# A second stretch of early upper products per tile, and the last stores and reloads issued by ScalarE

## What was changed

A second stretch of upper products, of up to 12 blocks, is put between the fifth and the sixth batch of tiles 12 to 48. It has its own buffer, its own load, its own place in the order of the two PSUM slots, and its own three sums on VectorE. The schedule at the top is recomputed: before, 35 stretches at tile ends held 440 of the 1225 upper products and 785 came behind the loop, in 53 pieces; after, 35 stretches at tile ends hold 317, 36 in the middle hold 328, and 580 come behind the loop, in 51 pieces. The jobs that get shorter are those of row tiles 2 to 28. The stores of the output and the reloads of x1 in the second dense layer, both DMA issues, move from GpSimd to ScalarE, among its square roots.

```diff
-SLEN = 20
-EARLY, DONE_TO = {}, [t_ + 1 for t_ in range(NT)]
-for t_ in range(12, NT - 2):
-    room = min(SLEN, (HI - 1 - t_) * ND3 // TN - 3)
-    r_ = max(range(2, 34), key=lambda r: (min(room, t_ - DONE_TO[r]), -r))
-    n_ = min(room, t_ - DONE_TO[r_])
-    if n_ >= 5:
-        EARLY[t_] = (r_, DONE_TO[r_], DONE_TO[r_] + n_)
-        DONE_TO[r_] += n_
-EARLY_TILES = sorted(EARLY)
+SLEN = {"end": 20, "mid": 12}
+STRETCH, DONE_TO = {"end": {}, "mid": {}}, [t_ + 1 for t_ in range(NT)]
+for t_ in range(12, NT - 1):
+    for kind_ in ("end", "mid"):
+        room = min(SLEN[kind_], (HI - 1 - t_) * ND3 // TN - 3) if kind_ == "end" else SLEN[kind_]
+        r_ = max(range(2, 34), key=lambda r: (min(room, t_ - DONE_TO[r]), -r))
+        n_ = min(room, t_ - DONE_TO[r_])
+        if n_ >= 5:
+            STRETCH[kind_][t_] = (r_, DONE_TO[r_], DONE_TO[r_] + n_)
+            DONE_TO[r_] += n_
+STRETCHES = {kind_: sorted(STRETCH[kind_]) for kind_ in STRETCH}
...
             SEQ["turned", t_ + 1] = len(SEQ)
-    if t_ in EARLY:
-        SEQ["early", t_] = len(SEQ)
+        if j_ == 4 and t_ in STRETCH["mid"]:
+            SEQ["mid", t_] = len(SEQ)
+    if t_ in STRETCH["end"]:
+        SEQ["end", t_] = len(SEQ)
 
...
+        held_mid = carve([P, SLEN["mid"], TN], BF16)
...
 
-        def early_counts(n):
+        def held(kind, n):
+            if kind == "mid":
+                return held_mid[:, 0:n, :]
             flat = hs0.rearrange("p t f -> p (t f)")
...
-            def load_early(t):
-                r, h0, h1 = EARLY[t]
-                e = EARLY_TILES.index(t)
+            def load_stretch(kind, t):
+                r, h0, h1 = STRETCH[kind][t]
+                e = STRETCHES[kind].index(t)
                 if e >= 1:
-                    sp.wait_ge(s("pb"), seq("early", EARLY_TILES[e - 1]) + 1)
+                    sp.wait_ge(s("pb"), seq(kind, STRETCHES[kind][e - 1]) + 1)
                 sp.wait_ge(s("at_stored"), 32 * (r + 1))
-                sp.dma_start(early_counts(h1 - h0).rearrange("p h d -> p (h d)"), counts[r][:, h0 * TN:h1 * TN]).then_inc(s("ld_early"), 16)
+                sp.dma_start(held(kind, h1 - h0).rearrange("p h d -> p (h d)"), counts[r][:, h0 * TN:h1 * TN]).then_inc(s("ld_" + kind), 16)
...
-                if t in EARLY:
-                    load_early(t)
+                for kind in ("mid", "end"):
+                    if t in STRETCH[kind]:
+                        load_stretch(kind, t)
...
 
-            def load_x1(t):
-                if t >= 3:
-                    pool.wait_ge(s("x1_used"), t - 2)
-                pool.dma_start(xt[0:TN, t % 3, :], x1d[t * TN:(t + 1) * TN]).then_inc(s("ld_x1%d" % (t % 3)), 16)
-
-            def store_out(t):
-                pool.wait_ge(s("o_ready"), t + 1)
-                pool.dma_start(out[t * TN:(t + 1) * TN], yo[0:TN, t % 4, :]).then_inc(s("out%d" % (t % 4)), 16)
-
-            pool.wait_ge(s("x1_stored"), 16 * NT)
-            for t in range(3):
-                load_x1(t)
-            for t in range(NT):
-                store_out(t)
-                if t + 3 < NT:
-                    load_x1(t + 3)
-            for j in range(4):
-                pool.wait_ge(s("out%d" % j), 16 * len(range(j, NT, 4)))
-
         def act_shared(act):
...
 
+            def pass_on(kind, t):
+                act.wait_ge(s("ev"), seq(kind, t))
+                act.wait_ge(s("read_" + kind), STRETCHES[kind].index(t) + 1)
+                act.nop().then_inc(s("ev"), 1)
+
             def self_in(t):
...
                 act.activation(hs[k][0:TN, t, D:2 * D], tmp[0:TN, n % 2, :], ACT.Copy).then_inc(s("h1"), 1)
+
+            def load_x1(t):
+                if t >= 3:
+                    act.wait_ge(s("x1_used"), t - 2)
+                act.dma_start(xt[0:TN, t % 3, :], x1d[t * TN:(t + 1) * TN]).then_inc(s("ld_x1%d" % (t % 3)), 16)
+
+            def store_out(t):
+                act.wait_ge(s("o_ready"), t + 1)
+                act.dma_start(out[t * TN:(t + 1) * TN], yo[0:TN, t % 4, :]).then_inc(s("out%d" % (t % 4)), 16)
 
...
                     types(t + 1)
-                    for j in range(4, BT - 1):
-                        batch(t, j)
+                    batch(t, 4)
+                    if t in STRETCH["mid"]:
+                        pass_on("mid", t)
+                    batch(t, 5)
                     node_t(t)
-                    batch(t, BT - 1)
+                    batch(t, 6)
                     node_a(0, t)
...
                 node_b(1, t)
+            act.wait_ge(s("x1_stored"), 16 * NT)
+            for t in range(3):
+                load_x1(t)
             for t in range(NT):
                 act.wait_ge(s("var2"), t + 1)
                 act.activation(rstd[0:TN, t:t + 1], mv[0:TN, t, 1:2], ACT.Sqrt, bias=epst[0:TN, 0:1]).then_inc(s("rs2"), 1)
+                if t >= 1:
+                    store_out(t - 1)
+                if t >= 1 and t + 2 < NT:
+                    load_x1(t + 2)
+            store_out(NT - 1)
+            for j in range(4):
+                act.wait_ge(s("out%d" % j), 16 * len(range(j, NT, 4)))
 
...
-            def early(t):
-                r_, h0, h1 = EARLY[t]
-                n = seq("early", t)
+            def stretch(kind, t):
+                r_, h0, h1 = STRETCH[kind][t]
+                n = seq(kind, t)
                 b_ = before(n)
-                held = early_counts(h1 - h0)
-                pe.wait_ge(s("ld_early"), 16 * (EARLY_TILES.index(t) + 1))
+                at = held(kind, h1 - h0)
+                pe.wait_ge(s("ld_" + kind), 16 * (STRETCHES[kind].index(t) + 1))
                 pe.wait_ge(s("hs_ready"), t)
                 for h in range(h0, h1):
-                    r = pe.matmul(b_[0:TN, 0:ND3], held[0:TN, h - h0, :], hs0[0:TN, h, :], start=(h == h0), stop=(h == h1 - 1))
+                    r = pe.matmul(b_[0:TN, 0:ND3], at[0:TN, h - h0, :], hs0[0:TN, h, :], start=(h == h0), stop=(h == h1 - 1))
...
                     types(t + 1)
-                    for j in range(4, BT - 1):
-                        batch(t, j)
+                    batch(t, 4)
+                    if t in STRETCH["mid"]:
+                        stretch("mid", t)
+                    batch(t, 5)
                     x1_in(t)
-                    batch(t, BT - 1)
+                    batch(t, 6)
                     x1_node(t)
-                    if t in EARLY:
-                        early(t)
+                    if t in STRETCH["end"]:
+                        stretch("end", t)
 
...
-            def early_sum(t):
-                r_ = EARLY[t][0]
-                b_ = slot(seq("early", t))
-                v.wait_ge(s("pb"), seq("early", t) + 1)
+            def stretch_sum(kind, t):
+                r_ = STRETCH[kind][t][0]
+                b_ = slot(seq(kind, t))
+                v.wait_ge(s("pb"), seq(kind, t) + 1)
                 a, n_ = acc[0:TN, r_, :], norm[0:TN, r_:r_ + 1]
                 link(v.scalar_tensor_tensor(a, b_[0:TN, 0:D], n_, a, ALU.mult, ALU.add))
                 link(v.scalar_tensor_tensor(a, b_[0:TN, D:2 * D], n_, a, ALU.mult, ALU.add))
-                v.scalar_tensor_tensor(a, b_[0:TN, 2 * D:ND3], n_, a, ALU.mult, ALU.add).then_inc(s("early_read"), 1)
+                v.scalar_tensor_tensor(a, b_[0:TN, 2 * D:ND3], n_, a, ALU.mult, ALU.add).then_inc(s("read_" + kind), 1)
...
                     row_sum(t - 1)
-                    for j in range(5, BT):
-                        batch(t, j)
+                    batch(t, 5)
+                    if t in STRETCH["mid"]:
+                        stretch_sum("mid", t)
+                    batch(t, 6)
                 else:
```

More of the change, by code:

```diff
@@ L682, in act_fast @@
                     act.activation(hot[:, n % RING, :], hotb[:, c, :], ACT.Copy, scale=wexp[:, c:c + 1]).then_inc(s("wm"), 1)
-                if t - 1 in EARLY:
-                    act.wait_ge(s("early_read"), EARLY_TILES.index(t - 1) + 1)
-                    act.nop().then_inc(s("ev"), 1)
+                if t - 1 in STRETCH["end"]:
+                    pass_on("end", t - 1)
                 if t + 1 < NT:
@@ L1263, in dve_fast @@
                 weights(t)
-                if t - 1 in EARLY:
-                    early_sum(t - 1)
+                if t - 1 in STRETCH["end"]:
+                    stretch_sum("end", t - 1)
                 if more:
```

## The computation

```python
def _L0_gnn_ref(h, emb_rel, loop_weight, attn_fc_w, attn_fc2_w, src, dst, etype):
    Ws, Wd, Wr = jnp.split(attn_fc_w, 3, axis=1)
    hs = h[src]
    a = hs @ Ws.T + h[dst] @ Wd.T + emb_rel[etype] @ Wr.T
    e = jax.nn.leaky_relu((a @ attn_fc2_w.T)[:, 0], 0.01)
    w = jnp.exp(e - segment_max(e, dst)[dst])
    alpha = w / segment_sum(w, dst)[dst]
    agg = segment_sum(alpha[:, None] * hs, dst)
    agg = jnp.where(deg[:, None] > 0, agg, h)
    return agg + h @ loop_weight

def _layer(h, e_h, src, dst, iso_mask, norm, W_r, W_sl, W_el):
    self_msg = jnp.where(iso_mask[:, None], h @ W_el, h @ W_sl)
    msg = (e_h + h[src]) @ W_r
    agg = segment_sum(msg, dst)
    return rrelu(agg * norm + self_msg)

x = _layernorm(x + _L0_gnn_ref(x, ...))
x = _layernorm(x + two_layers(x, ...))   # _layer twice, with e_h = rel_embed[edge_type]
```

## Baseline

| | before |
|---|---|
| median of 3 runs | 2781.97 us (2781.02 to 2782.77) |
| the profiled execution | 2786.6 us, span 2784.7 us |
| TensorE matmuls busy | 2159.4 us (78%), 16208 instructions |
| VectorE busy | 2045.8 us (73%), 4582 instructions |
| ScalarE busy | 1226.1 us (44%), 3215 instructions |
| GpSimd busy | 1646.5 us (59%), 1772 instructions |
| mean granted TensorE clock | 0.907 of full speed |
| DMA | 463.51 MB, mean 166 GB/s |

### Profiler output for the unedited kernel

The page is one execution under the profiler, slowest core; times in us unless marked ns, Lnnn a source line. Parts: engine busy times, 40 slices in busy tenths (PEclk is TensorE's granted clock), DMA queues, the critical chain, the costliest instruction groups (busy, mean ns, idle before and its releaser), DMA issues. The chain is left out here.

```text
span 2784.7 us, 45435 instructions
## 1 busy us (share of the span) xinstructions
PE 2159.4 (78%) x16208; PEld 1814.4 (65%) x16208; DVE 2045.8 (73%) x4582; ACT 1226.1 (44%) x3215; POOL 1646.5 (59%) x1772
## 2 busy tenths in 40 slices
PE   1367666667676777788788788888887999999997
PEld 0256555556566666576576577667666876888886
DVE  5879998888897898798798798888887456333332
ACT  1255665456455555455555555655645223000000
POOL 6767777777777777777777777777774000111110
PEclk9988887888888988889899899898989999999999
DMA  8545555455554555555555555555554454666664
GB/s 219 157 131 156 172 164 149 148 161 160 170 166 145 168 169 146 176 164 154 177 162 160 174 163 169 169 165 172 158 151 150 118 156 141 211 213 213 212 214 135
DMA packets 174832, 463.51 MB, mean 166 GB/s; under 512 B 87436, under 2 KB 102384, under 8 KB 154777
## 3 DMA queue, kind: packets, MB, share of 16 engines
q1 hardware_dynamic: 116050, 339.10, 36.2%
q0 software_dynamic: 56800, 120.58, 18.1%
q10 hardware_dynamic: 1752, 0.86, 0.2%
HBM read 362.54 MB, written 97.84 MB: 165 GB/s over the span
## 5 line engine op out<-in xcount | busy, mean ns | idle before, releaser
L553 POOL DMA_INDIRECT arena<-rows,srcw x1617 | 1543.5, 955 | 517.9 <-issue 491.9
L1108 DVE TENSOR_TENSOR arena<-bank,idx 128x2000 bf16<-128x2000 bf16 (+3 forms) x700 | 560.8, 854 | 18.8 <-PE pair L800 15.6
L800 PE MATMUL pair<-arena 128*128 128x250 bf16 x2500 | 350.6, 288 | 280.3 <-DVE arena L1108 225.2
L945 PE MATMUL pair<-arena 125*125 125x384 bf16 x3285 | 551.4, 326 | 1.6 <-DVE arena L1309 1.6
L594 ACT ACTIVATE arena<-pair 99x264 f32<-99x264 f32 (+2 forms) x410 | 279.5, 713 | 588.2 <-PE pair L800 467.1
L945 PEld LDWEIGHTS pair<-arena 125*125 125x125 bf16 x3285 | 447.4, 136 | 103.3 <-issue 8.4
L870 PE MATMUL bank<-arena 128*125 128x130 f32 x3300 | 492.6, 321 | 0.0
L682 ACT ACTIVATE arena<-arena,wexp 128x128 f32<-128x128 bf16 x1650 | 489.8, 389 | 1.6
L870 PEld LDWEIGHTS bank<-arena 128*125 128x125 f32 x3300 | 485.5, 229 | 0.1
L800 PEld LDWEIGHTS pair<-arena 128*128 128x128 bf16 x2500 | 240.8, 103 | 360.6 <-DVE arena L1108 295.0
L564 POOL DMA_DIRECT2D out_dram<-arena x50 | 26.5, 531 | 550.5 <-DVE arena L1334 550.5
(11 more groups left out here) (252 smaller groups left out, 2355.5 us busy)
## 6 DMA issues: line engine op xcount, KB each, us to landing
arena<-counts SPq DMA_DIRECT2D x106, 812.5 KB, 4.5
counts<-arena SPq DMA_DIRECT2D x50, 1562.5 KB
arena<-dst SPq DMA_DIRECT2D x50, 1056.0 KB
arena<-etype SPq DMA_DIRECT2D x50, 1056.0 KB
arena<-rows,srcw POOLq DMA_INDIRECT x1617
arena<-counts SPq DMA_DIRECT2D x14, 281.2 KB, 2.8
edge_terms<-arena SPq DMA_DIRECT2D x200, 12.4 KB
xt<-in_x_dram SPq DMA_DIRECT2D x50, 62.5 KB
```

The costliest lines, as they stand in the source:

```text
L553: pool.indirect_dma_start(out=rows[:, q, c, :], out_offset=None, in_=rows0, in_offset=bass.IndirectOffsetOnAxis(ap=srcw[:, q, c:c + 1], ax ...
L800: r = pe.matmul(group_of(n, gi), ohl[:, sl, gi * GC + c, :], ohm[:, sl, gi * GC + c, :], start=(c == 0), stop=(c == GC - 1))
L945: r = pe.matmul(o, ring[0:TN, m % RD, h - h0, :], hs[k][0:TN, h, :], start=(h == first), stop=(h == last - 1))
L1108: return v.tensor_tensor(hot_.rearrange("p c (j t) -> p c j t", t=2), iotap[:, 0:w].rearrange("p (j t) -> p j t", t=2)[:, None, :, :].broa ...
```

## Timing with the edit

The edit saved 1.0% of the run time.

| | before | after |
|---|---|---|
| median | 2781.63 us (6 runs, 2780.47 to 2782.77) | 2752.53 us (6 runs, 2749.73 to 2754.27) |
| ratio | 1 | 0.9895, 95% interval 0.9882 to 0.9907 |
| profiled execution, span | 2786.6 us, 2784.7 us | 2749.37 us, 2746.7 us |

The kernel is 29.1 us faster; by the interval, 26 to 33 us.

The account below looks back on a forecast made before the run. The prediction took GpSimd's gathers (41.25 us per tile) to bound the loop and TensorE the stretch behind it. Its terms: 2782 - 33 (products) + 6 (short jobs) - 1 (stores) = 2754 us, between 2744 and 2774 us.

Parts of the forecast that it names:

- Products off the tail: Behind the loop, where TensorE sets the pace: 205 matmuls leave, 162 ns each, taking 33.2 us off the path.
- 6 us lost to short jobs: Behind the loop: VectorE, about 2.5 us per job, limits many of jobs 2 to 28, giving back 6 us.
- No price in the loop: Tile loop: 1 to 2 us more per tile fits VectorE's free 2.4 us, so the loop keeps GpSimd's pace.
- 1 us for the stores: Second dense layer: stores and reloads on ScalarE lie beside busy TensorE; only the last store counts, about 1 us gained.
- The way to the other side: Loop rival: half-speed products hold VectorE 2.8 us beyond its sums; 54 us lost, near 2800 us; slower 0.05.

## Afterwards

### Why the forecast total came out right, and which of its terms did not

The kernel became 29.1 us faster (2781.63 to 2752.53 us), and the main cause is the first dense layer's stretch behind the loop: from its first to its last job it takes 146.7 us instead of 175.8, because 205 of its 785 products are now done in the loop. With this shortening taken back, and the stretches left in the loop, the kernel took 2779.12 us. The rest is from the moved stores and reloads: 7.6 us with that move alone, 3.8 us when it is added to the new schedule. The prediction's total of 2754 us is 1.5 us off, and that closeness is luck: it took the gain behind the loop for 2 us too small and that of the stores for 3 to 7 us too small, and left out 3 to 4 us that the loop pays.

**Products off the tail: 33 us, right.** 617 matmuls in 100 us, 162 ns each, is the pace of TensorE behind the loop, before and after. 205 of them are 33.2 us.

**6 us lost to short jobs: right in kind, 4.1 us in size.** The estimate was 2.5 us of VectorE per job, 2.07 us busy and an exchange with ScalarE, and that short jobs would not go below it. The timeline of TensorE in the changed kernel shows two jobs of 7 and 5 products:

```profile
2200.75 1.35 PE L960 MATMUL pair<-arena 125*125 125x384 bf16 x7 [0.17 <-DVE arena L1326]
...
2203.24 1.03 PE L960 MATMUL pair<-arena 125*125 125x384 bf16 x5 [0.29 <-DVE arena L1326]
...
2205.73 2.33 PE L960 MATMUL pair<-arena 125*125 125x384 bf16 x13 [0.29 <-DVE arena L1326]
```

They begin 2.49 us apart whether they hold 7 or 5 products, and TensorE waits for the third sum of VectorE. The loss is 33.2 - 29.1 = 4.1 us and not 6. One reason that the trace shows is that a short job can hide behind a longer one beside it, since there are two result banks (a job of 2 products began 1.1 us ahead of the next, at 2190.14 and 2191.22 us); the estimate did not count this.

**No price in the loop: wrong by 3 to 4 us.** The step said that GpSimd's gathers, 41.25 us per tile, set the loop's pace and that VectorE's 2.4 us of waiting per tile would take up 1 to 2 us of new work. The gathers did keep the pace, and the new work was 2.07 us per tile; VectorE's wait for rows fell by 75.5 us while its sums and its wait for products grew by 74.6. But nothing is waited for behind the last gather, and there the last tiles pay: 40.6 us to the first job instead of 38.0 in the traces. With the stores moved and the jobs as long as before, the new loop took 2779.12 us and the old one 2774.74 us, 4.4 us less.

The step also took a wait for free time. With three more sums per tile in the changed kernel, 41.6 us of work against 42.7 us of waiting left, the kernel took 2835.68 us, 83 us more: a tile grew by 2.88 us for 1.16 us of sums. The rest is TensorE at a lower clock. It waits for VectorE's last mask of the tile, and with the sums ahead of that mask this pause grew from 1.77 to 2.93 us; behind it in the tile read here, the granted clock was 0.63 instead of 1.00, and the last batch, the node product and the last stretch took 4.61 us instead of 2.93. From 1000 to 2000 us 20 of 23 tiles show this. In one of the other 3, with as long a pause but the clock at 1.00, that work took as long as in the changed kernel, and so did VectorE's waits for it. Part of the wait for rows was not free even before that: where the changed kernel has none, as in the tile from 1427.8 to 1469.6 us, VectorE waits 1.2 us for ScalarE's scaled copy instead, and the tile takes 41.78 us, over the gathers' 41.25.

**1 us for the stores: wrong, 3.8 to 7.6 us.** The step said that only the last store counts, and named no row for the 1 us. From the last store to the end of the span pass 11.0 us where GpSimd stores and 4.0 us where ScalarE does. What decides is which engine ends last: with all stores and reloads on ScalarE, and GpSimd only waiting for the stores, the gap is 11.7 us and the time 2758.09 us; with the reloads on GpSimd, the last of which it issues 30 us ahead of the end (2716.6 of 2746.9 us), the gap is 3.5 us and the time 2751.77 us. The page "DMA: Bandwidth & Descriptors" of the Trainium skill, section "Specifications", gives a first byte after about 1 us for a DMA that GpSimd issues and about 0.6 us for one of ScalarE. By that the move would be worth 0.4 us, as an estimate. No run here times the first byte; the runs show that the 7 us come back with a mere wait on GpSimd, so they are not the DMA's.

**The way to the other side did not open.** It took half-speed products, 12 of which would hold VectorE 2.8 us. (By the prediction's own terms it is 12 x 0.324 - 1.48 = 2.4 us, what the sixth batch hides taken off, and 38 us in place of 54.) In the changed kernel 12 products of a stretch take 2.11 us and 10 take 1.79, as in the jobs behind the loop, and VectorE waits 36.8 / 36 = 1.02 us per tile for them. The way was near, though: with the three more sums the clock did fall at most tiles' ends.

**The sum.** Jobs -29.1, stores -7.6, loop +4.4 make -32.3 us; measured are -29.1, interval -33 to -26. The parts are known to some 3 us each, and the stores' is the loosest: added to the new schedule they gave 3.8 us (2756.37 to 2752.53), and with that the sum is -28.5. Why the same move gave 7.6 us on the old schedule is not shown. The parts of the prediction, -27, -1 and 0, made -28.

### What to carry to other kernels

A stretch bound by TensorE gets shorter by the count of products taken out (here 162 ns each) only down to the floor of the engine that reads the results: work out that floor per job, as here 2.5 us. Before filling a wait with work, ask what the other engines finish during it and which of them then stands still longer: here TensorE's pause grew, its clock fell, and 1.16 us more cost 2.88 us per tile. Let GpSimd be done before the end; even a mere wait kept to the end cost some 6 us.

### What the runs showed of the hardware

GpSimd as the last engine to finish costs some 7 us at the end of the span, and 3.8, 5.6 and 7.6 us in the three timed comparisons with the kernel that differs in it (6.3 us between two that ran side by side). The gap from the last store to the end was 10.9 to 11.7 us in the three traces in which GpSimd waited for the last store, and 3.5 to 4.0 us in the five in which it did not; which engine issued the DMAs made no difference to that. What GpSimd does in these 7 us, no trace shows.

A longer pause of TensorE went with a lower clock behind it. In the changed kernel, from 1000 to 2000 us, it pauses for 1.4 to 1.8 us before a tile's last batch, and the two matmuls of the node product behind that took 0.81 us in every tile; in the tile read here the granted clock was 1.00 (2.4 GHz). With three more sums the pause is 2.6 to 2.9 us, and in 20 of 23 tiles the work behind it takes 1.5 to 1.7 us longer, at a granted clock of 0.63 and 0.64 in the two tiles read here; in 3 tiles it does not.
